# Sums over the target's edges in a graph network kernel: eight places for one-hots in place of four, and a wait of its own for the copy of the weight columns

## The chip, the cores and the metric

The kernel runs on one core of a Trainium2 chip. The metric is the device time of one launch, in microseconds (us). TensorE (PE) multiplies matrices, VectorE (DVE), ScalarE (ACT) and GpSimd (POOL) work on tiles of 128 partitions in the on-chip memory SBUF, SyncE (SP) starts transfers. Each engine runs its own list of instructions; semaphores order them.

## The reference

A graph of 3125 nodes with 128 features and 100000 edges, sorted by target. Four layers follow one another; each gathers rows by an edge's source, weights them, and sums them by the edge's target:

```python
# layer 1: 8 heads; layer 3, twice: 4 heads and loops
agg = jax.ops.segment_sum(alpha[..., None] * v_j, dst, num_segments=n)
# layer 2: one weight for each edge
out = jax.ops.segment_sum(msg, dst, num_segments=n_nodes) + bias
out = jax.ops.segment_sum(alpha[:, :, None] * xl[src], dst, num_segments=n_nodes)
```

with alpha a softmax over the edges of one target. The kernel divides by the sum of the weights after the sum over edges, so with heads the weights themselves are summed too: 8 further columns beside the 128.

## The kernel before

Scores, softmax and projections are stages of their own and are not touched. What is changed is `aggregate` (L1317 on), the sum over the target's edges. It is called four times: "l1g" (8 heads), "l2g" (no heads, one weight for each edge), and "l31g" and "l32g" (4 heads). The rows to be summed were written to DRAM (`scr_spill`) by the stage before.

Edges lie in groups of 128 (one for each partition) times C = 16 columns. Two groups form a turn; M = 26 turns make a sum. A turn has T = 4 steps (k), a step has U = 4 columns of both groups (e = 0, 1). The two columns with the same number in the pair of groups belong to one tile of 128 target nodes. The text counts steps through the whole sum, q = 4m + k. For each step:

- SyncE loads the rows of both halves into VIN (L1461), two transfers of 256 KB, once VectorE has built the step two before (same places).
- VectorE *builds* the messages: one instruction for each half multiplies 128 x 512 values of VIN by the edge's weight and writes them to MSG (L1350 with heads, L1354 without).
- GpSimd writes for each half the *distance* between 0..127 and the label of each edge's target in its tile (L989, called at L1434), 128 x 512, into the place for one-hots.
- ScalarE copies the weight columns into MSG (L1447, with heads), squares the distance (L1448), and takes relu(1 - x) (L1450): 1 where the distance is 0, else 0. That is the one-hot.
- TensorE (L1422) multiplies one-hot and messages, 4 columns times 2 halves into 4 places of PSUM, which gives the sums by target. A float32 matmul shows as two instructions in the trace: 16 in a step.
- VectorE *adds* each of the four results to the accumulator of its tile (L1370), which alternates between SUMS[0] in buffer TT and SUMS[1] in buffer FW. The tile numbers come from registers; VectorE loads 16 of them at the start of each turn (L1003, called at L1359).

VectorE's order in a turn: build step k+1, wait for the matmuls of step k, add step k, for k = 0 to 3, then the loop's end and the next 16 numbers. MSG and VIN have four places, used as `slot(k, e) = (2 * k + e) % T`, so that steps two apart share them. The one-hots use the same four places, in FW. The semaphore `s_sum` counts finished steps of TensorE and starts at 2, so that GpSimd's wait before a distance of step q (`m * T + (k + 1)`) means: the matmuls of step q - 2 are done. ScalarE waits for the distance, and only through it for TensorE.

Of the kernel before, what the change touches and what calls it, by code (L numbers as in the profile page):

```python
# [7 lines left out]
ACT = mybir.ActivationFunctionType  # L8
# [3 lines left out]
P = 128  # L12
N, E, D = 3125, 100000, 128
# [8 lines left out]
U = 4  # L22
# [79 lines left out]
def gnn_kernel(nc, A, out):  # L102
    ctx = ExitStack()
    with ctx:
# [81 lines left out]
        def over(buf, at, shape, dt=F32, parts=P):  # L186

            n = 1
            for s in shape:
                n *= s  # L190
            if dt in (BF16, U16):
                v = buf[0:parts, at:at + (n + 1) // 2].bitcast(dt)[:, 0:n]
            else:
                v = buf[0:parts, at:at + n]
                if dt != F32:
                    v = v.bitcast(dt)
            if len(shape) == 1:
                return v
            names = "abcd"[:len(shape)]
            sizes = {m: s for m, s in zip(names[1:], shape[1:])}  # L200
            return v.rearrange(f"p ({' '.join(names)}) -> p {' '.join(names)}", **sizes)
# [1108 lines left out]

        VIN = over(XT, 0, [T, U, D])
        MSG = over(XT, 2048, [T, U, D + HD])
        OH4 = over(FW, 0, [T, U, P])

        SUMS = over(TT, 0, [NT, D + HD]), over(FW, T * U * P, [NT, D + HD])

        def aggregate(tag, heads, add, eps=0.0):  # L1317
# [8 lines left out]
            loops = heads and not add  # L1326
            landed = 32
            s_oh, s_dist, s_sq = sem(tag + "_oh"), sem(tag + "_dist"), sem(tag + "_sq")
            hot = lambda n: OH4[:, n]
            slot = lambda k, e: (2 * k + e) % T  # L1330
            M = G // 2
            per = T * (2 + U)
# [8 lines left out]
            with sem.block() as block:  # L1341
                @block.vector
                def _(dve):
# [13 lines left out]
                    def turn_of(m, last):  # L1357
                        t = Step(s_v, 0 if last else m, per)
                        tiles = tiles_of(dve, ENG.DVE, bt, m * (2 * C))  # L1359
                        for k in range(T):  # L1360
                            if k < T - 1:
                                build(t, m, k + 1)
                            elif not last:
                                build(t, m + 1, 0)
                            dve.wait_ge(s_sum.sem, m * T + (k + 3))
                            for j in range(U):

                                acc = SUMS[j % 2][:, bass.ds(tiles[k * U + j], 1), 0:W]
                                t.wait_for(dve, t.k - 1)
                                t.inc(dve.tensor_tensor(acc, acc, sums(k)[:, j:j + 1, 0:W], ALU.add))  # L1370
                        return t
# [38 lines left out]

                @block.tensor
                def _(pe):
                    pe.sem_inc(s_sum.sem, 2)  # L1413
                    with pe.Fori(0, M) as m:
                        for k in range(T):

                            pe.wait_ge(s_v.sem, ready(m, k, 1))
                            pe.wait_ge(s_oh.sem, m * (2 * T) + (2 * k + 2))
                            for j in range(U):
                                for e in range(2):  # L1420
                                    n = slot(k, e)
                                    ins = pe.matmul(sums(k)[:, j, 0:W], hot(n)[:, j, :], MSG[:, n, j, 0:W],  # L1422
                                                    start=e == 0, stop=e == 1)
                            ins.then_inc(s_sum.sem, 1)

                @block.gpsimd
                def _(pool):

                    with pool.Fori(0, M) as m:
                        for k in range(T):  # L1430
                            for e in range(2):

                                pool.wait_ge(s_sum.sem, m * T + (k + 1))
                                distance(pool, hot(slot(k, e)), dl, m * (2 * C) + (e * C + k * U)).then_inc(s_dist.sem, 1)  # L1434

                @block.scalar
                def _(act):

                    act.sem_inc(s_sq.sem, 1)
                    with act.Fori(0, M) as m:  # L1440
                        for k in range(T):
                            for e in range(2):
                                n, nth = slot(k, e), 2 * k + e
                                act.wait_ge(s_dist.sem, m * (2 * T) + (nth + 1))

                                if heads:
                                    act.activation(MSG[:, n, :, D:W], head(LA[:, bass.ds(m * 2 + e, 1), k * U:(k + 1) * U, :]), ACT.Copy)  # L1447
                                act.activation(hot(n), hot(n), ACT.Square).then_inc(s_sq.sem, 1)  # L1448
                                act.wait_ge(s_sq.sem, m * (2 * T) + (nth + 2))
                                act.activation(hot(n), hot(n), ACT.Relu, bias=ones[:, 0:1], scale=-1.0)\  # L1450
                                   .then_inc(s_oh.sem, 1)
                    if loops:
                        own = over(XT, 4400, [NT, heads])
                        act.wait_ge(s_own.sem, 1)
                        act.activation(own, own, ACT.Exp, scale=-1.0).then_inc(s_own.sem, 1)
# [747 lines left out]
```

## Time and profile before

| what | value |
|---|---|
| median of three runs | 10171.68 us (10170.67 to 10190.63) |
| profiled execution, its own time | 10165.04 us |
| span of that execution in the trace | 10163.1 us |
| TensorE, VectorE, ScalarE, GpSimd busy | 50%, 69%, 33%, 60% of the span |
| granted TensorE clock, mean | 0.652 of full |

The profile shows one execution, so durations read from it are compared with 10165.04 us, and the span is about 2 us less than the time of the launch. "Busy" is the sum of the instructions' durations, and instructions of one engine can overlap a little. "Idle before, released by" names whose semaphore ended an engine's wait. The clock is in parts of the full 2.4 GHz; 0.5 is 1.2 GHz. The page's own chain of waits covers only the last stretch of the program (layer norm on VectorE), which is not touched.

### The profile page before, as it was taken

To read this page: it belongs to the slowest core of one execution; us is meant where nothing else is said; L and a number is where in the kernel's file an instruction comes from. 1 tells how busy PE (TensorE), PEld (TensorE's weight loads), DVE (VectorE), ACT (ScalarE), POOL (GpSimd) and SP (SyncE) were. 2 spreads that over 40 slices of the span, in tenths; PEclk is the share of its full clock that TensorE was granted. 3 is DMA by queue.
4 is the path that set the end of the run, shared out by engine and by line. 5 is a ranking of instruction groups with operands and counts; after the bars stand their busy time and mean duration, and the time that the engine had idled before them with its cause. 6 is when DMAs were issued, how large, how long until landed. Compare 5 with 4: busy or idle time off the path is not lost. (4 is left out here: it accounts for less than half of the span.)

```text
span 10163.1 us, 132884 instructions
## 1 busy us (share of the span) xinstructions
PE 5060.8 (50%) x26068; PEld 4146.1 (41%) x26069; DVE 7006.0 (69%) x15119; ACT 3317.1 (33%) x7017; POOL 6047.1 (60%) x5966
## 2 busy tenths in 40 slices
PE   0110155555658888464734544463444464444444
PEld 0110134455627666353324443353444354444444
DVE  9969946666736666784226666777777787777778
ACT  5412225555612222482201111461111184111166
POOL 0037767777757777370027775354777565777745
PEclk9555556666656777697956565785555597555578
DMA  0002222222336666251885554242344243444434
GB/s 13 0 19 50 50 51 51 50 50 51 48 59 179 179 180 180 74 159 38 226 222 154 155 154 124 87 129 68 99 100 101 69 149 97 101 101 101 101 98 124
DMA packets 958787, 1027.54 MB, mean 101 GB/s; under 512 B 118102, under 2 KB 715903, under 8 KB 958707
## 3 DMA queue, kind: packets, MB, share of 16 engines
q1 hardware_dynamic: 740819, 586.17, 19.4%
q0 software_dynamic: 187936, 413.32, 18.3%
q10 hardware_dynamic: 29952, 27.28, 0.9%
q14 instruction: 64, 0.52, 0.0%
q8 instruction: 16, 0.26, 0.0%
HBM read 666.25 MB, written 360.04 MB: 101 GB/s over the span
## 5 line engine op out<-in xcount | busy, mean ns | idle before, releaser
L1104 PE MATMUL psum<-sb_qt,sb_fw 128*128 x6688 | 1714.9, 432 | 1784.6 <-DVE sb_xt L993 1762.7
L1104 PEld LDWEIGHTS psum<-sb_qt,sb_fw 128*128 128x128 f32 x6688 | 1459.9, 307 | 2018.9 <-issue 2018.9
L998 POOL DMA_INDIRECT sb_xt<-scr_tab_xl,sb_xt x1664 | 1664.8, 1000 | 709.9 <-issue 488.5
L1153 ACT ACTIVATE sb_fw<-psum 128x512 f32<-128x512 bf16 x840 | 501.4, 597 | 3820.7 <-PE psum L1098 3814.0
L989 POOL TENSOR_TENSOR sb_fw<-sb_iota,sb_dl 128x512 f32<-128x512 bf16 x832 | 1014.4, 1239 | 900.2 <-PEq L1413 485.5
L1422 PE MATMUL psum<-sb_xt,sb_fw 128*128 128x136 f32 (+1 forms) x6656 | 916.4, 295 | 539.2 <-ACT sb_fw L1450 255.3
L998 POOL DMA_INDIRECT sb_xt<-scr_tab_msg,sb_xt x832 | 804.8, 967 | 481.9 <-issue 231.0
L1422 PEld LDWEIGHTS psum<-sb_xt,sb_fw 128*128 128x128 f32 x6656 | 839.5, 200 | 616.9 <-ACT sb_fw L1450 526.1
L998 POOL DMA_INDIRECT sb_xt<-scr_tab_dst,sb_xt x880 | 854.7, 971 | 284.4 <-issue 262.6
L998 POOL DMA_INDIRECT sb_xt<-scr_tab_kv,sb_xt x832 | 810.5, 974 | 284.9 <-issue 228.9
L592 POOL DMA_INDIRECT sb_la<-in_edge_attr,sb_kept x672 | 710.3, 1057 | 284.3 <-issue 219.4
L1350 DVE TENSOR_TENSOR sb_xt<-sb_xt,sb_la 128x512 f32<-128x512 f32 x624 | 601.4, 1004 | 115.7 <-issue 114.2
L985 DVE TENSOR_TENSOR sb_fw<-sb_iota,sb_dl 128x512 bf16<-128x512 bf16 x840 | 581.6, 693 | 58.3 <-issue 46.2
L1450 ACT ACTIVATE sb_fw<-sb_fw,sb_ones 128x512 f32<-128x512 f32 x832 | 600.6, 722 | 27.2
L1074 DVE TENSOR_TENSOR sb_fw<-sb_xt,psum 128x512 f32<-128x512 f32 x416 | 285.6, 687 | 462.7 <-DMA sb_xt<-scr_tab_xl,sb_xt 456.2
L1684 PE MATMUL psum<-sb_xt,sb_fw 128*128 128x130 f32 x1768 | 363.2, 369 | 457.7 <-ACT sb_fw L1729 457.7
L484 PE MATMUL psum<-sb_ident,sb_tt 128*128 128x128 f32 x448 | 108.2, 422 | 962.7 <-DVE sb_tt L454 791.5
L1098 PE MATMUL psum<-sb_ident,sb_fw 128*128 128x128 bf16 x3360 | 495.7, 297 | 141.9 <-DVE sb_fw L985 141.9
L1448 ACT ACTIVATE sb_fw<-sb_fw 128x512 f32<-128x512 f32 x832 | 512.7, 616 | 107.8 <-POOL sb_fw L989 103.2
L1684 PEld LDWEIGHTS psum<-sb_xt,sb_fw 128*128 128x128 f32 x1768 | 311.6, 264 | 508.2 <-DVE sb_acc L1631 271.9
L484 PEld LDWEIGHTS psum<-sb_ident,sb_tt 128*128 128x128 f32 x448 | 86.4, 220 | 984.0 <-DVE sb_tt L454 796.4
L470 ACT ACTIVATE sb_tt<-sb_tt 128x1024 f32<-128x1024 f32 x278 | 293.8, 1057 | 556.4 <-DVE sb_tt L460 502.6
(405 smaller groups left out, 11150.8 us busy)
## 6 DMA issues: line engine op xcount, KB each, us to landing
sb_xt<-scr_spill SPq DMA_DIRECT2D x832, 256.0 KB, 3.2
scr_spill<-sb_xt SPq DMA_DIRECT2D x624, 256.0 KB, 2.4
scr_spill<-sb_tt SPq DMA_DIRECT2D x208, 256.0 KB
scr_tab_msg<-sb_fw SPq DMA_DIRECT2D x50, 1024.0 KB, 5.3
scr_tab_msg<-sb_fw SPq DMA_DIRECT2D x25, 2048.0 KB, 17.1
scr_attr<-sb_la SPq DMA_DIRECT2D x208, 128.0 KB, 1.8
sb_xt<-scr_attr ACTq DMA_DIRECT2D x208, 128.0 KB
sb_xt<-scr_tab_xl,sb_xt POOLq DMA_INDIRECT x1664
```

What stands on the lines that cost most here:

```text
L592: pool.indirect_dma_start(out=ATTRS[:, slot, j, :], out_offset=None, in_=A["edge_attr_64"][:, :], in_offset=bass.IndirectOffsetOnAxis(ap=r ...
L985: return eng.tensor_tensor(to, bc(iota16[:, :], 1, U), bc(labels[:, bass.ds(at, U)], 2, P), ALU.is_equal)
L989: return eng.tensor_tensor(to, bc(iota16[:, :], 1, U), bc(labels[:, bass.ds(at, U)], 2, P), ALU.subtract)
L998: pool.indirect_dma_start(out=ring[:, j, :], out_offset=None, in_=table, in_offset=bass.IndirectOffsetOnAxis(ap=idx[:, j:j + 1], axis=0))\
L1098: m = pe.transpose(turned(b)[:, j, :], OH16[:, b, j, :], ident16[:, :])
L1104: m = pe.matmul(qps(b)[:, j, 0:qw], OHT[:, b, j, :], qt[:, bass.ds(tiles[j], 1), :].rearrange("p a q -> p (a q)"), start=True, stop=True)
L1153: act.activation(OHT[:, b, :, :], turned(b), ACT.Copy).then_inc(s_ohc.sem, 1)
L1350: t.inc(dve.tensor_tensor(MSG[:, n, :, 0:D].rearrange("p a (h c) -> p a h c", h=heads), VIN[:, n, :, :].rearrange("p a (h c) -> p a h c", ...
L1422: ins = pe.matmul(sums(k)[:, j, 0:W], hot(n)[:, j, :], MSG[:, n, j, 0:W], start=e == 0, stop=e == 1)
L1448: act.activation(hot(n), hot(n), ACT.Square).then_inc(s_sq.sem, 1)
L1450: act.activation(hot(n), hot(n), ACT.Relu, bias=ones[:, 0:1], scale=-1.0)\
L1684: m = pe.matmul(sums[:, j, 0:W0], HOT[:, k, j, :], RA[:, k, j, :], start=True, stop=True)
```

## The change

The one-hots get eight places: four in FW as before (`OH4`), and four in TT behind the accumulator (`OH8`), columns 3400 to 5447. Step k of a turn and half e use place 2k + e, so a place is used again after four steps. `s_sum` starts at 4. GpSimd's wait reads as before and now means the matmuls of step q - 4; VectorE's wait before its adds has a number that is larger by 2 and means the same as before. MSG still has four places, so ScalarE's copy of the weight columns gets a wait of its own on `s_sum` (the matmuls of step q - 2), and copy and wait stand ahead of the wait for the distance.

```diff
-        OH4 = over(FW, 0, [T, U, P])
+        OH4, OH8 = over(FW, 0, [T, U, P]), over(TT, NT * (D + HD), [T, U, P])
...
-            hot = lambda n: OH4[:, n]
+            hot = lambda n: OH4[:, n] if n < T else OH8[:, n - T]
...
-                            dve.wait_ge(s_sum.sem, m * T + (k + 3))
+                            dve.wait_ge(s_sum.sem, m * T + (k + 1 + T))
...
-                    pe.sem_inc(s_sum.sem, 2)
+                    pe.sem_inc(s_sum.sem, T)
...
-                                    n = slot(k, e)
-                                    ins = pe.matmul(sums(k)[:, j, 0:W], hot(n)[:, j, :], MSG[:, n, j, 0:W],
+                                    ins = pe.matmul(sums(k)[:, j, 0:W], hot(2 * k + e)[:, j, :], MSG[:, slot(k, e), j, 0:W],
...
                                 pool.wait_ge(s_sum.sem, m * T + (k + 1))
-                                distance(pool, hot(slot(k, e)), dl, m * (2 * C) + (e * C + k * U)).then_inc(s_dist.sem, 1)
+                                distance(pool, hot(2 * k + e), dl, m * (2 * C) + (e * C + k * U)).then_inc(s_dist.sem, 1)
...
                                 n, nth = slot(k, e), 2 * k + e
-                                act.wait_ge(s_dist.sem, m * (2 * T) + (nth + 1))
-
                                 if heads:
+                                    act.wait_ge(s_sum.sem, m * T + (k - 1 + T))
                                     act.activation(MSG[:, n, :, D:W], head(LA[:, bass.ds(m * 2 + e, 1), k * U:(k + 1) * U, :]), ACT.Copy)
-                                act.activation(hot(n), hot(n), ACT.Square).then_inc(s_sq.sem, 1)
+                                act.wait_ge(s_dist.sem, m * (2 * T) + (nth + 1))
+                                act.activation(hot(nth), hot(nth), ACT.Square).then_inc(s_sq.sem, 1)
                                 act.wait_ge(s_sq.sem, m * (2 * T) + (nth + 2))
-                                act.activation(hot(n), hot(n), ACT.Relu, bias=ones[:, 0:1], scale=-1.0)\
+                                act.activation(hot(nth), hot(nth), ACT.Relu, bias=ones[:, 0:1], scale=-1.0)\
                                    .then_inc(s_oh.sem, 1)
```

ScalarE's instructions for step k = 2, both halves, in the first sum. Semaphore numbers are used again from stage to stage and shown by the first name that each had: df_pe is here `s_dist` (distance written), df_v is `s_sq`, rs_v is `s_sum` (matmuls done). Before:

```order
L1447 ISA [waits df_pe]
L1447 ACTIVATE sb_xt<-sb_la 128x4x8
L1448 ACTIVATE sb_fw<-sb_fw 128x512
L1449 REGISTER_ALU
L1450 ACTIVATE sb_fw<-sb_fw,sb_ones 128x512 [waits df_v]
```

and with the change (line numbers are those of the changed file):

```order
L1445 ISA [waits rs_v]
L1445 ACTIVATE sb_xt<-sb_la 128x4x8
L1447 ACTIVATE sb_tt<-sb_tt 128x512 [waits df_pe]
L1448 REGISTER_ALU
L1449 ACTIVATE sb_tt<-sb_tt,sb_ones 128x512 [waits df_v]
```

The copy (`sb_xt<-sb_la`) stood behind the wait for the distance and now stands ahead of it, behind a wait for TensorE; the square took over the wait for the distance, and in this step it works in TT.

GpSimd's distances from step k = 1 to k = 2, before:

```order
L989 ISA [waits rs_v]
L989 TENSOR_TENSOR sb_fw<-sb_iota,sb_dl 128x512
L1433 REGISTER_ALU
L989 ISA [waits rs_v]
L989 TENSOR_TENSOR sb_fw<-sb_iota,sb_dl 128x512
```

and with the change:

```order
L989 ISA [waits rs_v]
L989 TENSOR_TENSOR sb_fw<-sb_iota,sb_dl 128x512
L1432 REGISTER_ALU
L989 ISA [waits rs_v]
L989 TENSOR_TENSOR sb_tt<-sb_iota,sb_dl 128x512
```

Nothing is moved on GpSimd; its wait stands at the same place, and the distances of steps 2 and 3 go to TT.

## Rows read from the trace of the kernel before

**Rows 1.** The page: the sums' matmuls and weight loads, busy, mean ns, idle before.
```profile
L1422 PE MATMUL psum<-sb_xt,sb_fw 128*128 128x136 f32 (+1 forms) x6656 | 916.4, 295 | 539.2 <-ACT sb_fw L1450 255.3
...
L1422 PEld LDWEIGHTS psum<-sb_xt,sb_fw 128*128 128x128 f32 x6656 | 839.5, 200 | 616.9 <-ACT sb_fw L1450 526.1
```

**Rows 2.** Windows: the four sums, first to last instruction.
```profile
4233.20:4587.00 353.80, 221.87 (x1664) 201.12 (x1664) 298.37 (x627) 298.31 (x624) 253.10 (x208) 0.98 0.50 154
6455.80:6840.70 384.90, 249.96 (x1664) 235.23 (x1664) 300.45 (x627) 273.05 (x416) 249.71 (x208) 0.87 0.45 142
8142.90:8497.00 354.10, 222.80 (x1664) 202.05 (x1664) 298.28 (x627) 298.56 (x624) 253.16 (x208) 0.98 0.50 154
9749.20:10105.50 356.30, 221.80 (x1664) 201.05 (x1664) 297.86 (x627) 298.31 (x624) 258.38 (x208) 0.98 0.49 153
```

**Rows 3.** Waits in the first sum: engine, line, waited for: us, times, longest.
```profile
PEld psum L1422 <- ACT sb_fw L1450: 143.0, 102, 2.7
...
PE psum L1422 <- DVE sb_fw L1370: 33.9, 25, 1.6
DVE sb_tt L1370 <- PE psum L1422: 16.6, 28, 2.1
```

**Rows 4.** Timeline, first sum, GpSimd, one turn: start, us, engine, line.
```profile
4371.06 2.04 POOL L989 TENSOR_TENSOR sb_fw<-sb_iota,sb_dl 128x512 f32<-128x512 bf16 x2 [1.02 <-PE psum L1422]
4374.02 2.12 POOL L989 TENSOR_TENSOR sb_fw<-sb_iota,sb_dl 128x512 f32<-128x512 bf16 x2 [0.92 <-PE psum L1422]
```

**Rows 5.** Timeline, the same turn, VectorE: builds L1350, adds L1370.
```profile
4363.35 1.29 DVE L1350 TENSOR_TENSOR sb_xt<-sb_xt,sb_la 128x512 f32<-128x512 f32 x2 [1.46 <-issue]
...
4365.49 2.14 DVE L1350 TENSOR_TENSOR sb_xt<-sb_xt,sb_la 128x512 f32<-128x512 f32 x2
...
4371.12 0.30 DVE L1370 TENSOR_TENSOR sb_tt<-sb_tt,psum 128x136 f32 x1 [0.53 <-PE psum L1422]
...
4372.06 2.19 DVE L1350 TENSOR_TENSOR sb_xt<-sb_xt,sb_la 128x512 f32<-128x512 f32 x2
...
4376.60 0.69 DVE L1350 TENSOR_TENSOR sb_xt<-sb_xt,sb_la 128x512 f32<-128x512 f32 x1 [1.45 <-issue]
```

**Rows 6.** Timeline, the same turn, TensorE.
```profile
4368.76 2.12 PE L1422 MATMUL psum<-sb_xt,sb_fw 128*128 128x136 f32 x16 [1.68 <-ACT sb_fw L1450]
4371.72 2.12 PE L1422 MATMUL psum<-sb_xt,sb_fw 128*128 128x136 f32 x16 [0.84 <-ACT sb_fw L1450]
4375.19 2.12 PE L1422 MATMUL psum<-sb_xt,sb_fw 128*128 128x136 f32 x16 [1.35 <-DVE sb_fw L1370]
```

**Rows 7.** Timeline, short windows: single instructions on GpSimd and VectorE.
```profile
4365.50 1.58 POOL L989 TENSOR_TENSOR sb_fw<-sb_iota,sb_dl 128x512 f32<-128x512 bf16 x1
...
4366.10 1.53 DVE L1350 TENSOR_TENSOR sb_xt<-sb_xt,sb_la 128x512 f32<-128x512 f32 x1
...
4371.06 1.04 POOL L989 TENSOR_TENSOR sb_fw<-sb_iota,sb_dl 128x512 f32<-128x512 bf16 x1 [1.02 <-PE psum L1422]
...
4372.06 1.58 DVE L1350 TENSOR_TENSOR sb_xt<-sb_xt,sb_la 128x512 f32<-128x512 f32 x1
```

**Rows 8.** Groups of the first sum: busy, mean ns, idle before.
```profile
L989 POOL TENSOR_TENSOR sb_fw<-sb_iota,sb_dl 128x512 f32<-128x512 bf16 x204 | 249.1, 1240 | 95.5 <-PE psum L1422 95.5
...
L1350 DVE TENSOR_TENSOR sb_xt<-sb_xt,sb_la 128x512 f32<-128x512 f32 x207 | 200.0, 1007 | 37.7 <-issue 36.2 <-DMA sb_xt<-scr_spill 1.5
```

**Rows 9.** DMA issues of that sum's loads, KB each, us to landing.
```profile
sb_xt<-scr_spill SPq DMA_DIRECT2D x156, 256.0 KB, 3.1
```

**Rows 10.** Timeline, second sum: GpSimd, VectorE, TensorE.
```profile
6562.68 4.48 POOL L989 TENSOR_TENSOR sb_fw<-sb_iota,sb_dl 128x512 f32<-128x512 bf16 x4 [3.09 <-PE psum L1422]
...
6565.26 2.44 DVE L1354 TENSOR_TENSOR sb_xt<-sb_xt,sb_qt 128x512 f32<-128x512 f32 x2 [1.55 <-issue]
...
6567.84 5.46 PE L1422 MATMUL psum<-sb_xt,sb_fw 128*128 128x128 f32 x32 [3.55 <-DVE sb_xt L1354]
6574.64 2.05 PE L1422 MATMUL psum<-sb_xt,sb_fw 128*128 128x128 f32 x16 [1.34 <-DVE sb_fw L1370]
```

More of the change, by code:

```diff
@@ L1443, in _ @@
                                 n, nth = slot(k, e), 2 * k + e
+                                if heads:
+                                    act.wait_ge(s_sum.sem, m * T + (k - 1 + T))
+                                    act.activation(MSG[:, n, :, D:W], head(LA[:, bass.ds(m * 2 + e, 1), k * U:(k + 1) * U, :]), ACT.Copy)
                                 act.wait_ge(s_dist.sem, m * (2 * T) + (nth + 1))
-                                if heads:
-                                    act.activation(MSG[:, n, :, D:W], head(LA[:, bass.ds(m * 2 + e, 1), k * U:(k + 1) * U, :]), ACT.Copy)
-                                act.activation(hot(n), hot(n), ACT.Square).then_inc(s_sq.sem, 1)
+                                act.activation(hot(nth), hot(nth), ACT.Square).then_inc(s_sq.sem, 1)
                                 act.wait_ge(s_sq.sem, m * (2 * T) + (nth + 2))
-                                act.activation(hot(n), hot(n), ACT.Relu, bias=ones[:, 0:1], scale=-1.0)\
+                                act.activation(hot(nth), hot(nth), ACT.Relu, bias=ones[:, 0:1], scale=-1.0)\
                                    .then_inc(s_oh.sem, 1)
```

## The prediction, before the run

> **What bounds the stage now.** I read the page first. the largest share of TensorE's idle time before the sums' matmuls and weight loads ends with ScalarE's last pass for a one-hot, L1450 [rows 1]. Then the stretches: the change touches only the four sums, 354, 385, 354 and 356 us long [rows 2]. That is 1449 us of 10163; all else stays as it is. A sum has 104 steps, in 26 turns of four. With about 8 us of preamble (two memsets, first builds) taken off, a turn is (353.8 - 8) / 26 = 13.3 us in three sums and (384.9 - 8) / 26 = 14.5 us in the second, the one without weight columns.
>
> Then who waits for whom in the first sum: TensorE's loads for ScalarE 143 us, TensorE for VectorE 34 us, VectorE for TensorE only 17 us [rows 3]. So there is a ring: matmuls of step q-2 end, GpSimd writes two distances, ScalarE turns the last into one-hots, TensorE starts step q. The timeline gives its size. Matmuls end at 4370.88 (4368.76 + 2.12), GpSimd runs 4371.06 to 4373.10, and ScalarE and TensorE follow until 4377.3 (4375.19 + 2.12): 6.4 us for two steps [rows 4, 6]. This is the wait that the change takes away.
>
> But VectorE is nearly as tight. In a turn it idles 0.53 us for TensorE and 1.45 us at the loop's end, where it loads 16 tile numbers [rows 5]. The rest is adds and builds, and the builds are stretched: a pair takes 1.29 us where GpSimd is quiet, 2.14 and 2.19 us where it works [rows 5]. One at a time, this is a strict alternation. GpSimd's distance that is issued at 4365.50, when a build has just begun, lasts 1.58 us, to 4367.08, and the second build, issued at 4366.10, lasts to 4367.63, which is 0.55 us after the distance ends [rows 7]. An undisturbed distance takes 1.04 us [rows 7], and two take 2.04 [rows 4], so one can start every 1.00; an undisturbed build pair, 1.29 us, lets the next instruction start after 1.20, 0.60 a build. So a distance and a build never overlap; whichever asked first goes first. The average build is 1007 ns and the average distance 1240 ns [rows 8], so both engines lose to each other all the time.
>
> The Trainium skill (SBUF — State Buffer, section SBUF: two separate sides) says the same in a rule: VectorE with two inputs in SBUF and GpSimd share a port pair that is an exclusive lock for the whole instruction. By it eight places for one-hots cannot shorten a turn below the lock's own work, and it gives no order to two claims that come together, on which the sum below hangs.
>
> **The change, part by part.** (1) Eight places for one-hots: GpSimd writes the distances of step q after the matmuls of q-4, not q-2. It adds no work; 208 distances per sum stay. It still does exactly two distances each time a step's matmuls end. What goes is TensorE's wait for ScalarE. (2) The copy's own wait: ScalarE may copy the weight columns of step q after the matmuls of q-2, and the square and the one-hot of q are queued behind it. From there ScalarE needs two times 1.4 us (298 us for 208 in rows 2), TensorE 2.12: about 5.3 us for two steps, under the 6.4 of now, and under VectorE's time below. I cost it at nothing, hidden by VectorE's builds; without that cover it would hold a turn at 10.6 us. One more wait per copy, some 0.05 us on an engine with 2.87 us of work in a step of 3.3, is hidden too; not hidden, it would be at most 624 x 0.05 = 31 us. (3) The places of steps 2 and 3 lie in TT instead of FW: same shapes, so nothing. (4) The loads of edge rows: issued at the build's end, landing in 3.1 us [rows 9]; the shortest time from a build to the same half's next use below is 3.4 us. Hidden.
>
> So what is late next? VectorE, with the lock. I lay out one turn of a sum with weight columns by the rules just read, from the start of its first build, in us: a distance 1.04 alone (the next can start after 1.00) and 0.90 once a build has ended; a build 0.55 once a distance has ended, a free pair 1.20; four adds 0.94, from 4371.12 to 4372.06 [rows 5]; 2.12 of matmuls; GpSimd starts 0.18 and VectorE's adds 0.23 after the matmuls' end [rows 4 to 6]; matmuls 0.13 after the build, which ended at 6567.70 before matmuls at 6567.84 [rows 10].
> Matmuls of step 0 ended at -0.5. Distance to 0.70, build 1.25, distance 2.15, build 2.70. Matmuls of step 1 from 2.83 to 4.95. Adds to 3.5, free pair to 4.8. Matmuls of step 2 from 5.0 to 7.15. Adds of step 1 from 5.18 to 6.12; GpSimd began at 5.13 and asks for its second distance at 6.12 too. In this trace such a tie goes to GpSimd: its second distance is due at 4372.06 (4371.06 + 1.00) and so is the build; the two distances take no more than 2.04 and the build 1.58 where 0.69 is free [rows 4, 7]. So distance to 7.16, build 7.71, distance 8.61, build 9.16. Matmuls of step 3 from 9.29 to 11.41. Adds to 10.0, pair to 11.28. Matmuls of step 4 from 11.45 to 13.57. Adds from 11.64, then loop end, 2.43 from the adds' start: 14.1. The matmuls of step 4 ended 0.5 before that, so the turn repeats itself: **14.1 us where it is 13.26 now**, from 4363.35 to 4376.60 [rows 5], +0.85. Before, TensorE's lateness held GpSimd back so that it reached the port after the turn's first two builds, which ran undisturbed; now it is at the port when VectorE comes.
>
> The second sum supports this. It has no copy, so a shorter ScalarE part, narrower adds (128 for 136 columns), and yet it is 31 us longer: GpSimd takes four distances in a run and TensorE stands 3.55 us for one pair of builds [rows 10]. Its ring is already looser. There I get 13.7 us with the clock up and 14.6 with it down once a turn (step 1's matmuls late by 0.9, and VectorE with them). It is mostly so already (clock 0.87 of full, rows 2), so I take the middle, 14.15 for 14.5.
>
> Start of a sum: the first matmuls of step 2 no longer wait 2.5 us for one-hots, but GpSimd's four extra distances meet the first builds: bounds -2.5 and +2, I take -1 each.
>
> **Sum**: 3 x 26 x 0.85 = +66, second sum 26 x -0.35 = -9, starts -4: +53 us. The profiled execution took 10165.0 us, so 10218; the median of the runs is 6.6 above it: **10225 us**.
>
> **Rivals.** (a) Faster. If VectorE wins the tie at 6.12, the same schedule gives 13.03 a turn, since matmuls then end just before a turn begins and its first build is free: -0.23 x 78 = -18, second sum -20, starts -4: 10130. It decides by which of two claims some hundredths apart comes first. For it: a claim 0.01 ahead is enough, since the build pair of 4365.49 went ahead of the distance of 4365.50 [rows 5, 7]; against it: the tie at 4372.06 [rows 7]. Further down lies the lock itself, 8 x 1.00 + 8 x 0.60 = 12.8 us a turn, which gives 10172 - 36 - 44 - 4 = 10088. (b) No change, 10152 to 10192: turns alternate between 13.0 and 14.1, or the ring was never more than one of two equal bounds. For it: VectorE loses just 0.53 us in a turn to TensorE, so there is little to win. (c) Slower still, by the clock. In my turn TensorE idles from -0.5 to 2.83, 3.3 us, against 1.68 now [rows 6]. In the second sum a pause of 3.55 was followed by 5.46 us for two steps, where one alone takes 2.05 [rows 10]: the clock was at 1.2 GHz for a part of them, and it is at 0.87 of 2.4 GHz over that sum against 0.98 over the others [rows 2]. If each turn's pause does this, step 1's matmuls end 0.9 later, the adds with them, and the turn is 14.95: +1.69 x 78 = +132, second sum 0, 10300. The Trainium skill (TensorE: Matmul & The Clock Gate, section Why this matters for your kernels) warns against idle gaps between bursts of matmuls for this reason; by it (c) would be the rule. The trace agrees in its second sum. I keep it a rival because the delayed matmuls also move GpSimd's claim, and one such turn in my schedule came out at 14.1 and left the next one at 13.0 to 13.6.
>
> **Chances.** Forecast 0.42, (c) 0.16, (b) 0.13, (a) 0.29. Within 0.2% (20 us) is what a measurement can't tell from no change. Slower by more 0.58, same 0.13, faster 0.29. The range goes from below (a) to (c): 10115 to 10300.
>
> **What would show it.** Right: TensorE's idle time before the sums' matmuls is ended by VectorE's builds, not ScalarE; distances average above 1240 ns or builds above 1007; first builds of a turn take over 2 us; granted clock of the first, third and fourth sum under 0.98; turns of 14 us. Wrong: turns of 13.0 with the first pair near 1.3 us; or ScalarE still ends TensorE's waits, which would mean that the copy's wait holds the one-hots.

## The result, and the profile after

| | us |
|---|---|
| before, median of its runs beside the changed kernel | 10175.19 |
| changed, median of four runs | 10247.92 (10239.44 to 10251.15) |
| ratio of changed to before | 1.0067, 95% interval 1.005 to 1.0085 |
| profiled execution of the changed kernel, its time and its span | 10239.44, 10237.6 |

Slower by 0.67%, some 73 us where 53 were forecast. The windows view puts all of it into the four sums [rows 2]. After the times stand the busy times of TensorE, its weight loads, VectorE, ScalarE and GpSimd, then the granted clock:

```profile
4231.80:4597.80 366.00, 239.02 (x1664) 220.95 (x1664) 298.40 (x626) 289.02 (x624) 272.14 (x208) 0.92 0.48 149
6471.50:6867.60 396.10, 250.26 (x1664) 234.77 (x1664) 316.31 (x627) 272.21 (x416) 259.42 (x208) 0.87 0.43 138
8169.60:8536.90 367.30, 236.11 (x1664) 217.64 (x1664) 302.38 (x627) 288.96 (x624) 266.76 (x208) 0.93 0.47 149
9787.20:10180.00 392.80, 246.39 (x1664) 229.30 (x1664) 318.97 (x627) 289.30 (x624) 258.61 (x208) 0.91 0.44 139
```

366.0, 396.1, 367.3 and 392.8 us where 353.8, 384.9, 354.1 and 356.3 stood: +12, +11, +13 and +37, together +73. The granted clock of the first, third and fourth sum was 0.98 and is 0.92, 0.93 and 0.91 of 2.4 GHz. The same rows show two different losses. In the first sum VectorE is busy for as long as before (298.40 us for 298.37) and TensorE for 17 us longer (239.02 for 221.87): that is the clock. In the second and fourth VectorE is busy for 16 and 21 us longer (316.31 for 300.45, 318.97 for 297.86): its builds are stretched further by GpSimd, and in the fourth TensorE's clock comes on top.

The page's groups of the sums' matmuls, which answer to [rows 1]; there is one for one-hots in FW and one for those in TT. Then the waits in the first sum, which answer to [rows 3], behind a line of the kernel before that [rows 3] leaves out:

```profile
L1421 PE MATMUL psum<-sb_xt,sb_fw 128*128 128x136 f32 (+1 forms) x3328 | 521.7, 319 | 426.2 <-DVE sb_xt L1350 270.4
...
L1421 PE MATMUL psum<-sb_xt,sb_tt 128*128 128x136 f32 (+1 forms) x3328 | 461.8, 295 | 131.1 <-DVE sb_xt L1350 99.3
```

```profile
PE psum L1422 <- ACT sb_fw L1450: 86.7, 75, 2.5
```

```profile
PE psum L1421 <- DVE sb_xt L1350: 115.5, 75, 3.5
PEld psum L1421 <- ACT sb_tt L1449: 100.7, 51, 3.7
...
DVE sb_tt L1370 <- PE psum L1421: 28.8, 28, 2.1
```

ScalarE ended 87 us of TensorE's waits before its matmuls in the first sum; now VectorE's builds end 115 us of them, and ScalarE 1 us. (The 34 us that [rows 3] give to VectorE's adds were ScalarE's too, in the turn that [rows 6] show: the one-hot there ended at 4375.14, the matmuls began at 4375.19.) The weight loads' line still names ScalarE, but that is the view's choice among several semaphores: for the matmuls at 4409.95 in the turn below, the last one-hot was written at 4407.59 and the build ended at 4409.82. VectorE's own waits for TensorE have grown, 17 to 29 us. The wait that was to go is gone, and others stand in its place.

A turn of the first sum and the one behind it, on GpSimd, VectorE and TensorE (start, us, engine, line; answers to [rows 4 to 7]):

```profile
4407.75 2.97 POOL L989 TENSOR_TENSOR sb_fw<-sb_iota,sb_dl 128x512 f32<-128x512 bf16 x2 [0.54 <-PE psum L1421]
...
4426.93 2.58 POOL L989 TENSOR_TENSOR sb_fw<-sb_iota,sb_dl 128x512 f32<-128x512 bf16 x2 [1.53 <-PE psum L1421]
```

```profile
4407.68 2.14 DVE L1350 TENSOR_TENSOR sb_xt<-sb_xt,sb_la 128x512 f32<-128x512 f32 x2 [1.46 <-issue]
...
4413.93 0.30 DVE L1370 TENSOR_TENSOR sb_tt<-sb_tt,psum 128x136 f32 x1 [1.97 <-PE psum L1421]
...
4422.37 2.14 DVE L1350 TENSOR_TENSOR sb_xt<-sb_xt,sb_la 128x512 f32<-128x512 f32 x2 [1.46 <-issue]
...
4426.98 0.29 DVE L1370 TENSOR_TENSOR sb_tt<-sb_tt,psum 128x136 f32 x1 [0.34 <-PE psum L1421]
...
4427.92 2.14 DVE L1350 TENSOR_TENSOR sb_xt<-sb_xt,sb_la 128x512 f32<-128x512 f32 x2
...
4435.46 0.69 DVE L1350 TENSOR_TENSOR sb_xt<-sb_xt,sb_la 128x512 f32<-128x512 f32 x1 [1.45 <-issue]
```

```profile
4409.95 3.75 PE L1421 MATMUL psum<-sb_xt,sb_fw 128*128 128x136 f32 x16 [2.38 <-DVE sb_xt L1350]
...
4424.64 2.12 PE L1421 MATMUL psum<-sb_xt,sb_fw 128*128 128x136 f32 x16 [2.37 <-DVE sb_xt L1350]
4426.78 2.12 PE L1421 MATMUL psum<-sb_xt,sb_tt 128*128 128x136 f32 x16
```

The second of them, from 4422.37 to 4435.46, takes 13.09 us, less than the 13.26 of before. The first, from 4407.68 to 4422.37, takes 14.69. They differ in one thing: at 4409.95 TensorE's first matmuls after its pause of 2.38 us take 3.75 us, not 2.12, so VectorE waits 1.97 us for them and not 0.34. The granted clock of the two turns, and of two like them in the fourth sum:

```profile
4407.70:4422.40 14.70, 9.83 (x64) 9.24 (x64) 11.28 (x25) 11.11 (x25) 10.47 (x8) 0.88 0.46 140
4422.40:4435.50 13.10, 8.46 (x64) 7.68 (x64) 11.31 (x25) 11.11 (x25) 10.51 (x8) 1.00 0.51 163
9901.90:9917.50 15.60, 9.87 (x64) 9.28 (x64) 12.13 (x24) 11.10 (x25) 9.98 (x9) 0.89 0.41 134
9917.50:9931.50 14.00, 8.46 (x64) 7.68 (x64) 12.12 (x24) 11.08 (x25) 9.96 (x9) 1.00 0.47 151
```

The fourth sum has 15.6 and 14.0 us for them. There even the turn at the full clock is slow, by something else:

```profile
9901.86 2.48 POOL L989 TENSOR_TENSOR sb_fw<-sb_iota,sb_dl 128x512 f32<-128x512 bf16 x2 [0.54 <-PE psum L1421]
```

```profile
9901.90 3.00 DVE L1350 TENSOR_TENSOR sb_xt<-sb_xt,sb_la 128x512 f32<-128x512 f32 x2 [1.57 <-issue]
```

```profile
9905.03 3.70 PE L1421 MATMUL psum<-sb_xt,sb_fw 128*128 128x136 f32 x16 [3.34 <-DVE sb_xt L1350]
...
9920.64 2.12 PE L1421 MATMUL psum<-sb_xt,sb_fw 128*128 128x136 f32 x16 [3.34 <-DVE sb_xt L1350]
```

GpSimd claims the port at 9901.86, VectorE's first build of the turn is issued at 9901.90, 0.04 us later, and the pair takes 3.00 us. In the first sum VectorE was at 4407.68 and GpSimd at 4407.75, and the pair took 2.14. So TensorE pauses 3.34 us instead of 2.38 in nearly every turn of the fourth sum. By the starts of VectorE's loads of tile numbers, the mean of the 25 full turns is 13.83, 15.06, 13.88 and 14.90 us in the four sums, where it was 13.29, 14.49, 13.31 and 13.40.

### The profile page after: what moved, and what is told of

Same layout as the page of the kernel before. It is cut to its first block and busy times, and to the rows that moved or that the text cites. A ratio compares the mean times of both kernels' runs of the same rounds, so it can differ in the third digit from the quotient of the medians.

```text
span 10237.6 us, 133196 instructions
## 1 busy us (share of the span) xinstructions
PE 5100.2 (50%) x26068; PEld 4199.8 (41%) x26069; DVE 7048.6 (69%) x15119; ACT 3287.0 (32%) x7017; POOL 6090.4 (59%) x5966
## 5 line engine op out<-in xcount | busy, mean ns | idle before, releaser
L989 POOL TENSOR_TENSOR sb_fw<-sb_iota,sb_dl 128x512 f32<-128x512 bf16 x416 | 533.8, 1304 | 841.4 <-PEq L1413 485.0
L1421 PE MATMUL psum<-sb_xt,sb_fw 128*128 128x136 f32 (+1 forms) x3328 | 521.7, 319 | 426.2 <-DVE sb_xt L1350 270.4
L1350 DVE TENSOR_TENSOR sb_xt<-sb_xt,sb_la 128x512 f32<-128x512 f32 x624 | 625.8, 1042 | 115.9 <-issue 115.6
L1421 PEld LDWEIGHTS psum<-sb_xt,sb_fw 128*128 128x128 f32 x3328 | 476.5, 222 | 467.2 <-ACT sb_tt L1449 224.3
L989 POOL TENSOR_TENSOR sb_tt<-sb_iota,sb_dl 128x512 f32<-128x512 bf16 x416 | 525.8, 1283 | 69.8 <-PE psum L1421 68.4
L1421 PE MATMUL psum<-sb_xt,sb_tt 128*128 128x136 f32 (+1 forms) x3328 | 461.8, 295 | 131.1 <-DVE sb_xt L1350 99.3
L1683 PEld LDWEIGHTS psum<-sb_xt,sb_fw 128*128 128x128 f32 x1768 | 310.5, 263 | 509.3 <-DVE sb_acc L1630 268.4
L1421 PEld LDWEIGHTS psum<-sb_xt,sb_tt 128*128 128x128 f32 x3328 | 432.2, 204 | 160.0 <-ACT sb_tt L1449 97.2
```

Of the source, the lines that this page charges most:

```text
L989: return eng.tensor_tensor(to, bc(iota16[:, :], 1, U), bc(labels[:, bass.ds(at, U)], 2, P), ALU.subtract)
L1350: t.inc(dve.tensor_tensor(MSG[:, n, :, 0:D].rearrange("p a (h c) -> p a h c", h=heads), VIN[:, n, :, :].rearrange("p a (h c) -> p a h c", ...
L1421: ins = pe.matmul(sums(k)[:, j, 0:W], hot(2 * k + e)[:, j, :], MSG[:, slot(k, e), j, 0:W], start=e == 0, stop=e == 1)
L1683: m = pe.matmul(sums[:, j, 0:W0], HOT[:, k, j, :], RA[:, k, j, :], start=True, stop=True)
```

## The experiments

All are read against the kernel before in runs on the same chip, with medians of 10155.9 us (e1 to e4), 10161.93 (e5, e7, e8, e10) and 10159.08 (e9, e11, e12); so kernels of different groups are compared by their ratios.

### e1: GpSimd behind step q-2 again, all else as changed

```diff
-                                pool.wait_ge(s_sum.sem, m * T + (k + 1))
+                                pool.wait_ge(s_sum.sem, m * T + (k + 3))
```

> The changed kernel with one number put back: GpSimd writes the distances of step q after the matmuls of q-2 again; eight places, the places in TT and the copy's own wait stay. Theory 1 (the loss comes from where GpSimd's claims on the shared port fall once TensorE no longer waits for one-hots, and from TensorE's longer pauses): turns of 13.26, 14.5, 13.3 and 13.4 us as before, total within 0.2% of before, about 10175. Theory 2 (the copy's own wait or the places in TT cost): stays near the changed kernel, about 10248.

Measured: 10176.54 us, 1.0026 of before (1.0012 to 1.0041). Most of the loss is gone with this one number, but not all, and the turns are not those of before. The profiled execution took 10199.97, above the median, and its sums look like this:

```profile
4235.60:4612.60 377.00, 246.88 (x1664) 229.69 (x1664) 300.69 (x625) 299.60 (x624) 248.47 (x208) 0.90 0.48 145
...
8167.20:8515.00 347.80, 221.68 (x1664) 201.06 (x1664) 297.78 (x626) 298.73 (x624) 264.36 (x208) 0.98 0.52 157
9759.60:10140.50 380.90, 243.32 (x1664) 225.74 (x1664) 302.52 (x626) 298.64 (x624) 250.40 (x208) 0.92 0.47 143
```

The third sum, 347.8 us, is quicker than before's 354.1, with turns of 13.05; the first and the fourth have a clock of 0.90 and 0.92 and, but for their last turns, turns between 13.4 and 15.4. Ten runs lie between 10157 and 10230. What is left of the change here is the copy ahead of the wait for the distance and the places in TT, so one of these, or nothing but a start that differs from one execution to the next, puts a sum into one pattern or the other; which of them it is was not tested. Theory 1 holds for the larger part; its claim that the turns of before come back falls.

### e2: the copy behind the wait for the distance

```diff
+                                act.wait_ge(s_dist.sem, m * (2 * T) + (nth + 1))
                                 if heads:
                                     act.wait_ge(s_sum.sem, m * T + (k - 1 + T))
...
-                                act.wait_ge(s_dist.sem, m * (2 * T) + (nth + 1))
```

> The changed kernel with ScalarE's copy and its wait behind the wait for the distance, as the copy stood before. Theory 1: ScalarE is covered, so nothing changes, about 10248 within 0.2%. Theory 2 (one-hots held back by the copy's wait): also no change, since the wait stays in the queue ahead of the square; only if the copy's place matters by itself does the time fall by more than 20 us.

Measured: 10228.62 us, 1.0073 (1.0056 to 1.0089). The changed kernel has 1.0067. With eight places the copy's place costs nothing that can be measured. The copy's wait for TensorE is in both kernels, so this run does not price the wait.

### e3: matmuls in TensorE's pause

```diff
                             ins.then_inc(s_sum.sem, 1)
+                            if k == 0:
+                                for j in range(6):
+                                    pe.matmul(sums(1)[:, j % U, 144:256], ident[:, :], iota[:, 0:112], start=True, stop=True)
```

> The changed kernel with six further float32 matmuls of 112 columns after step 0 of each turn, into columns of PSUM that nothing reads; they take about 1.6 us and lie in the pause of 2.4 to 3.3 us before step 1. Theory 1a (the clock's falls are most of the loss in the first and third sum): no falls, turns of 13.06 us in the first sum where 13.83 is the mean now, 14.0 in the second and fourth; sum -20 x 2 (first, third) -26 -23 = about -85, so 10160. Theory 1b (the port alone, whatever the clock): stays within 20 us of 10248.

Measured: 10188.8 us, 1.0028 (1.0017 to 1.0039): TensorE does more work and the kernel is 0.4% quicker than the changed one.

```profile
4230.60:4585.00 354.40, 262.37 (x1960) 244.50 (x1960) 298.01 (x620) 288.55 (x624) 268.39 (x208) 0.95 0.52 154
6458.70:6843.00 384.30, 268.45 (x1976) 252.60 (x1976) 316.16 (x623) 271.30 (x416) 256.89 (x208) 0.92 0.47 142
8144.70:8499.00 354.30, 260.86 (x1965) 242.59 (x1966) 299.54 (x622) 288.99 (x624) 269.06 (x208) 0.96 0.51 154
9751.30:10139.00 387.70, 278.07 (x1976) 261.92 (x1976) 316.77 (x622) 289.30 (x624) 258.01 (x208) 0.91 0.47 141
```

The clock is 0.95, 0.92, 0.96 and 0.91, where it was 0.92, 0.87, 0.93 and 0.91, and the first three sums lose 12 us each against the changed kernel, the fourth 5. In the first and third sum most turns now take 13.05 to 13.10 us. The falls get fewer, not none (6 for 12 in the first sum): the six matmuls leave a pause of about 2.0 us in front of step 1 in the fourth sum, where the clock hardly moved. The clock is a part of the loss, and this run does not size it in full. The expected 85 us were not reached; by the ratios it is about 40.

### e4, e5: GpSimd's claims gated by VectorE's builds

Instead of waiting for the matmuls of q-4, a distance waits until the builds of step q-2 are done; VectorE has then waited for those matmuls, so eight places are still needed and enough. The first turn is written out.

```diff
-                    with pool.Fori(0, M) as m:
+                    for k in range(T):
+                        for e in range(2):
+                            if k >= 2:
+                                pool.wait_ge(s_v.sem, start + (k - 3) * (2 + U) + 2)
+                            distance(pool, hot(2 * k + e), dl, e * C + k * U).then_inc(s_dist.sem, 1)
+                    with pool.Fori(0, M - 1) as m:
...
-                                pool.wait_ge(s_sum.sem, m * T + (k + 1))
+                                pool.wait_ge(s_v.sem, m * per + (per + start + (k - 3) * (2 + U) + 2))
```

> The changed kernel with GpSimd's distances of step q gated by VectorE's builds of step q-2 and no longer by TensorE's matmuls of q-4 (which that implies). A distance then starts when a pair of builds has ended, runs beside the adds, and the second one lies between the two builds of the next pair. Theory 1 (what matters is where the claims fall): adds 0.94, wait 0.1, build 0.55, distance 0.90, build 0.55 make 3.04 us a step, and at the turn's end the second distance lies in the pause: 4 x 3.04 + 1.49 - 0.90 = 12.8 us a turn in all four sums, with TensorE pausing about 1 us and at most 2.5 at the turn's end; -1.05 x 26, -2.3 x 26, -1.1 x 26 and -2.1 x 26 against the changed kernel: about 10080. Rival (eight places help no more than four, VectorE's own work decides): 10170 to 10200.

Measured: 10124.93 us, 0.9968 (0.9957 to 0.9979). Quicker than before, in all four sums turns of 13.3 to 13.4 us, alike to 0.03 us but for the first and last, and the clock at 0.98. Nearly all of the gain over the kernel before lies in the second sum, 354.6 us for 384.9; the other three are 1 to 2 us shorter. So this gate takes the loss away, but gives the sums with weight columns next to nothing. And 13.3 is not 12.8. On GpSimd and VectorE:

```profile
4404.59 2.48 POOL L989 TENSOR_TENSOR sb_fw<-sb_iota,sb_dl 128x512 f32<-128x512 bf16 x2 [0.74 <-DVE sb_xt L1350]
```

```profile
4402.05 2.36 DVE L1350 TENSOR_TENSOR sb_xt<-sb_xt,sb_la 128x512 f32<-128x512 f32 x2
...
4405.24 2.39 DVE L1350 TENSOR_TENSOR sb_xt<-sb_xt,sb_la 128x512 f32<-128x512 f32 x2
```

The builds end at 4404.41 and the distance starts at 4404.59, so it ends at about 4405.63, 0.4 us after VectorE wants to build again at 4405.24. The pair takes 2.39 us: a step is 3.2 and not 3.04.

In e5 the gate is the first of the two builds (`+ 1` for `+ 2` in both waits).

> As the run gated by VectorE's builds, but a distance of step q may start when the first build of step q-2 has ended, not the second: the claim then lies behind the second build and is served when that ends. Theory 1 (only where the claims on the port fall matters): the first distance ends 0.90 us after the builds, beside adds of 0.91; build 0.55, distance 0.90, build 0.55: 2.9 us a step where 3.2 were measured for the gate behind both builds, 12.2 to 12.5 us a turn where 13.3 were: about 85 us under that run, 0.992 of before. Rival (VectorE's turn is bounded by something else, or ScalarE's 2.8 us a step with its wait for TensorE binds): stays above 13 us a turn.

Measured: 10061.83 us, 0.9904 (0.9887 to 0.992). The claim now lies behind the second build, turns take 12.64 to 12.76 us, all alike but for the first and last, and the clock is at 0.98; 12.2 to 12.5 were expected:

```profile
4232.90:4568.80 335.90, 221.61 (x1664) 201.35 (x1664) 293.95 (x626) 294.12 (x624) 273.54 (x208) 0.98 0.55 162
6438.50:6776.00 337.50, 214.07 (x1664) 194.97 (x1664) 291.35 (x626) 275.09 (x416) 273.22 (x208) 0.98 0.55 162
8078.00:8414.00 336.00, 222.46 (x1664) 202.21 (x1664) 293.64 (x626) 294.10 (x624) 272.92 (x208) 0.98 0.55 162
9661.30:10000.40 339.10, 222.66 (x1664) 202.42 (x1664) 293.85 (x626) 294.19 (x624) 272.94 (x208) 0.98 0.55 161
```

Between the changed kernel (1.0067), e4 (0.9968) and e5 (0.9904) no work was changed, only when GpSimd may ask.

### e10: GpSimd's first claim in a turn some 0.2 us later

```diff
                                 pool.wait_ge(s_sum.sem, m * T + (k + 1))
+                                if k == 0 and e == 0:
+                                    for _ in range(3):
+                                        pool.sem_inc(s_late.sem, 1)
```

> The changed kernel with three semaphore increments, some 0.1 us, ahead of GpSimd's first distance of each turn, and nothing else. In the fourth sum GpSimd's claim came 0.04 us ahead of VectorE's first build of the turn, in the first sum 0.07 us behind it. Theory 1a (the order of these two claims decides between a turn of 14.0 and one of 13.06 us at the full clock): in the fourth sum the first builds of a turn take 2.14 us in place of 3.00, TensorE pauses 2.4 instead of 3.34 us, and the sum gets some 20 to 25 us shorter; total 20 to 40 us under the changed kernel. Rival (the difference of the sums has another cause): no change, or the 0.1 us is added to each turn, +10 us.

Measured: 10189.57 us, 1.0026 (1.0012 to 1.0039), 0.4% under the changed kernel by three instructions more. A turn's start in the fourth sum:

```profile
9911.46 2.14 DVE L1351 TENSOR_TENSOR sb_xt<-sb_xt,sb_la 128x512 f32<-128x512 f32 x2 [1.58 <-issue]
...
9911.65 1.40 POOL L989 TENSOR_TENSOR sb_fw<-sb_iota,sb_dl 128x512 f32<-128x512 bf16 x1 [0.77 <-PE psum L1422]
```

```profile
4233.00:4602.00 369.00, 239.47 (x1664) 221.39 (x1664) 299.80 (x623) 288.96 (x624) 264.79 (x208) 0.92 0.50 148
6473.00:6841.00 368.00, 230.93 (x1664) 213.76 (x1664) 299.14 (x627) 274.03 (x416) 268.84 (x208) 0.92 0.49 148
8141.70:8508.00 366.30, 238.02 (x1664) 219.73 (x1664) 299.01 (x627) 288.86 (x623) 267.02 (x208) 0.93 0.49 149
9753.90:10129.00 375.10, 243.34 (x1664) 225.86 (x1664) 302.54 (x627) 288.86 (x623) 263.67 (x208) 0.91 0.48 145
```

VectorE at 9911.46, GpSimd at 9911.65, and the pair takes 2.14 us. GpSimd starts 0.41 us after the matmuls' end (9909.12 + 2.12) and not 0.18, so the delay was 0.23 us where 0.1 was expected. The second and the fourth sum, which had this loss, fall from 396.1 to 368.0 and from 392.8 to 375.1 us; the first and third, which had not, stay at 369.0 and 366.3. That is what theory 1a named, a little smaller in the fourth sum (18 us for 20 to 25) and with the second sum on top. The falls of the clock stay (0.91 to 0.93), and with them turns of 14.5 and more.

### e7, e8: the load of tile numbers behind the turn's first builds

```diff
-                        tiles = tiles_of(dve, ENG.DVE, bt, m * (2 * C))
                         for k in range(T):
...
                                 build(t, m + 1, 0)
+                            if k == 0:
+                                tiles = tiles_of(dve, ENG.DVE, bt, m * (2 * C))
```

On the changed kernel:

> The changed kernel with VectorE's load of 16 tile numbers moved behind the builds of the turn's first step, so that it runs while the builds do; GpSimd's waits as in the change. Theory 1 (eight places give time back where VectorE has it, and the turn's pause causes both TensorE's long pause and the clock's falls): no pauses of TensorE over 2 us in most turns, clock near 1, 12.4 us a turn; 104 turns x (14.4 - 12.4) = about 200 us under the changed kernel, 10040 or 0.988 of before. Rival (the falls come from the port, not from the turn's end): under 100 us gained.

Measured: 10011.55 us, 0.9852 (0.9836 to 0.9869), below the 0.988 that was expected.

On the kernel before:

> The kernel before (four places) with the same move of the load. Theory 1: with four places the ring of TensorE, GpSimd and ScalarE, 6.4 us for two steps, holds a turn at 12.9 us; so 0.4 us less in 78 turns and up to 1.6 in 26: 0.992 to 0.994 of before, and slower than the changed kernel with the same move by 50 us. Rival (the ring is no bound, eight places are worth nothing): both come out within 20 us of each other.

Measured: 10088.49 us, 0.9927 (0.991 to 0.9944). Here four places hold a turn at 12.94 us in the first, third and fourth sum, close to the ring's size (two times 6.43 is 12.86), and ScalarE's one-hots end TensorE's waits again. VectorE has no slack there either: it waits 7 us for TensorE in the whole first sum. With eight places it is 77 us quicker: the change that cost 0.7% with VectorE's pause is worth 0.8% without it. The execution of e7 that was profiled took 10067.72, the other four 10004 to 10012, so its first sum may not be typical, but it shows that two patterns are open to this kernel too:

```profile
4233.80:4598.00 364.20, 238.68 (x1664) 220.80 (x1664) 316.82 (x626) 288.91 (x624) 251.50 (x208) 0.92 0.50 150
6467.50:6790.00 322.50, 214.18 (x1664) 195.05 (x1664) 307.03 (x627) 274.51 (x416) 287.23 (x208) 0.98 0.57 169
...
9684.20:10008.50 324.30, 222.42 (x1664) 202.16 (x1664) 308.95 (x627) 294.33 (x624) 274.96 (x208) 0.98 0.57 168
```

In the second and fourth sum the clock is at 0.98 and turns take 12.0 to 12.1 us; in the first it is at 0.92, and turns of 12.92 and 14.5 alternate. There the turn's end costs VectorE only 0.24 us, and TensorE still pauses 2.2 to 2.5 us, 35 times in that sum, behind build pairs of 3.03 us. So the pause at the turn's end is not the only thing that lets the clock fall; the part of theory 1 that says so holds for the other pattern alone.

### e9: both on the changed kernel

The gate of e5 and the load of e7.

> Both helpers on the changed kernel: distances of step q may start when the first build of step q-2 has ended, and the load of tile numbers runs behind the turn's first builds. Theory 1: the port's own work is left, 8 distances and 8 builds a turn, 0.90 + 0.55 each, 11.6 us, or what was seen in the regular turns of the load moved alone, 12.04 us, but now in every turn of all four sums and with the clock up: 104 x 12.0 against 104 x 12.7 of the gate alone, about 9985, 0.983 of before. Rival (ScalarE with 2.87 us a step and its wait for TensorE binds once VectorE is quicker): 12.5 us a turn or more, 10040.

Measured: 9997.76 us, 0.9838 (0.9822 to 0.9854), the best version of this study that computes the right sums: 161 us under before. Turns take 12.0 to 12.1 us in all four sums, one like the other but for the first and last. Its four runs lie between 9991 and 10003 us, four of e7's five between 10004 and 10012 and the fifth at 10068: by the ratios the gate adds 14 us to the load, but the two intervals overlap, so this is not shown; nor do four executions show that the time near 10068 cannot come up here.

### e11, e12: half of the distance, before and changed

GpSimd writes two of a step's four columns, so that two of four are summed with wrong one-hots; all other engines do their full work.

```diff
+        def half_distance(eng, to, labels, at):
+            return eng.tensor_tensor(to[:, 0:U // 2], bc(iota16[:, :], 1, U // 2), bc(labels[:, bass.ds(at, U // 2)], 2, P), ALU.subtract)
```

> The kernel before with GpSimd's distance over two of a step's four columns only (the other half of each place keeps what was there, so two of four columns are summed with wrong one-hots); ScalarE, TensorE and VectorE do all their work. A distance takes about 0.55 us. Theory 1 (port): the builds lose less, and the ring shrinks from 6.4 to about 5.4 us for two steps: 10.8 to 11.2 us a turn, some 2.3 x 78 + 3.5 x 26 = 270 us less than before.

> The changed kernel with the same halved distances. Theory 1 (the change loses only by what GpSimd takes from VectorE at the port, and by the pauses that this makes for TensorE): with half the claim the sign turns; VectorE's own 10.1 us a turn and TensorE's 8.5 are left, 10.3 to 10.8 us a turn, so 10 to 60 us under the halved kernel before. Rival (eight places in TT, or the copy's wait, cost by themselves; or the clock falls whatever the port does): slower than the halved kernel before by 50 us or more, as unhalved.

Measured: 10074.62 us (0.9917, 0.99 to 0.9933) and 9996.23 us (0.9836, 0.9819 to 0.9852). The groups of the first sum, before and changed:

```profile
L1353 DVE TENSOR_TENSOR sb_xt<-sb_xt,sb_la 128x512 f32<-128x512 f32 x208 | 138.7, 705 | 37.7 <-issue 37.7
L992 POOL TENSOR_TENSOR sb_fw<-sb_iota,sb_dl 128x256 f32<-128x256 bf16 x208 | 133.4, 662 | 330.5 <-PE psum L1425 193.0 <-PEq L1416 137.6
```

```profile
L1353 DVE TENSOR_TENSOR sb_xt<-sb_xt,sb_la 128x512 f32<-128x512 f32 x208 | 147.9, 747 | 39.9 <-issue 37.7 <-DMA sb_xt<-scr_spill 0.9
...
L992 POOL TENSOR_TENSOR sb_fw<-sb_iota,sb_dl 128x256 f32<-128x256 bf16 x104 | 78.6, 776 | 227.7 <-PEq L1416 137.6 <-PE psum L1424 90.2
```

The sign turns: with half the claim on the port the changed kernel is 78 us under its pair, where it was 73 above. Both gained less than I expected (270 us, and 10.3 to 10.8 us a turn; 12.42 and 11.83 were seen), so the sizes of that expectation were wrong, its order was right. The builds, 705 and 747 ns on average where they took 1007 and 1004, are near their undisturbed 690.

## Why the prediction was right, and where it was not

**What bounds the stage** held. TensorE waited for ScalarE; that wait went, and VectorE with the port was next. With four places and the load moved, e8 has a turn of 12.94 us, near the ring's 12.86, and e12 shows that with less on the port eight places pay.

**A distance and a build exclude each other, and who asks first goes first.** Shown by e10, where 0.23 us changes 18 to 28 us a sum, and by e4 and e5. The Trainium skill (SBUF — State Buffer, section SBUF: two separate sides) has it as an exclusive lock; the traces agree in each pair of 2.14 and 3.00 us. The prices 0.90 and 0.55 us add up to 11.6 us a turn (8 x 0.90 + 8 x 0.55, an estimate), and e9's regular turn is 12.04. The 12.8 us that rival (a) gave as the lock's own work were too high: they took the prices of each engine alone, 1.00 and 0.60.

**The turn of 14.1 us** is the step that failed, in all sums, and where 14.0 was measured it was luck. The schedule has two losses in one turn: a first pair of 2.70 us, and the tie at 6.12, of which it says "In this trace such a tie goes to GpSimd". At that tie, the first build behind the adds of step 1, VectorE came first in 92 of the 100 full turns:

```profile
4427.92 0.69 DVE L1350 TENSOR_TENSOR sb_xt<-sb_xt,sb_la 128x512 f32<-128x512 f32 x1
```

```profile
9923.89 0.68 DVE L1350 TENSOR_TENSOR sb_xt<-sb_xt,sb_la 128x512 f32<-128x512 f32 x1
```

GpSimd's second distance was due 1.00 us after its first, at 4427.93 and 9923.93, so VectorE was 0.01 and 0.04 us ahead and its build ran undisturbed. The forecast's own numbers say the same: GpSimd begins at 5.13, so it asks at 6.13 and VectorE at 6.12. In the first sum the turn is then the 13.03 of rival (a); 13.06 was seen. In the fourth sum rival (a)'s other half failed, that the turn's first build is then free: the loop's end takes VectorE 1.57 us there and 1.46 in the first sum, so GpSimd is 0.04 us ahead at the turn's start, and the first pair takes 3.00 us. The fourth pair, which the schedule has free at 1.28, takes 2.17. So the fourth sum's 14.0 is near 14.1, and its pause of 3.34 near 3.3, from other terms than those of the schedule. Where the tie did go to GpSimd at the full clock, mostly in the third sum, turns of 13.5 and 13.65 us alternate, the first with the tie and the second with a first pair of 2.7. The two losses came in one turn only once in the second sum and once in the fourth, in turns of 14.3 and 14.5.

**The clock.** I held it a rival at 0.16. It is what makes the first sum slower, and most of the third: turns at the full clock are 13.06 in the first, under the 13.26 of before (in the third also 13.5 to 13.7), and most of those with a fall 14.5 to 14.7. In the fourth the two losses add up: 7 of 25 turns are at the full clock, at about 14.03 for 13.37, which would be +17 us over the sum; the other 20 of its 37 come with the falls. These two are estimates from the turns of one execution. In the first sum's 356 us of matmuls the trace has 12 stretches at 1.2 GHz, where before had none. A fall costs 1.6 us, 14.69 for 13.09; rival (c) had 0.85 for it, on top of my 14.1, and in every turn. That it comes in only about half of the turns of the first and third sum, and after pauses of 2.4 us and not only of 3.3, is what I had not. The Trainium skill (TensorE: Matmul & The Clock Gate, section Why this matters for your kernels) warns of pauses between bursts; the trace agrees that a pause goes before each fall, and it shows nearly as many pauses of the same length with none: 23 of 2.2 to 2.4 us in the first sum, and 12 falls.

**So the sum was near by luck, in good part.** Forecast +22 a sum in the first, third and fourth and -9 in the second; measured +12, +13, +37 and +11. In the second I took the middle between full clock and a fall each turn, 14.15; it came out at 15.06, with pairs of 2.95 us at the turn's start, much as in the fourth, and the clock still at 0.87. Even its turns at the full clock take 13.9 us, not 13.7, and TensorE pauses over 3 us 24 times, where it was 7 times before. Errors of both signs cancelled, and the total of 73 lies between the forecast and rival (c).

**The copy's own wait at nothing** fits the trace, though no run has eight places without that wait. In the turn from 4422.37 ScalarE's copy waits 1.59 us for TensorE, and the last one-hot behind it is written at 4429.77, before the build that the same matmuls need ends at 4430.06. So it is hidden, but with only 0.3 us to spare. e2 shows that the copy's place costs nothing with eight places; whether it does in e1 was not tested. The edge rows: no wait of a build for a transfer shows in the changed first sum. The places in TT: in e12 they have no price that outweighs the gain.

What stays open: which claim falls where in the second sum before the change, what changes the order of two claims that come within 0.04 us of each other from one turn to the next, and why the clock falls in one pause of 2.4 us and not in the next of the same length. And how much of the 73 us is clock and how much port was not separated in full, since e3 did not stop the falls.

## What to carry to other kernels

Where two engines exclude each other at a port, more buffers for one of them do not only remove a wait, they move its claims; gate them at the moment when the other has just used the port (e5), not at the moment when the space comes free. Before deepening a ring, look at what the waiting engine will meet next, and take the fixed pause out first: moving a load of registers behind the builds was worth 0.7% alone, and together with the deeper ring 1.5%. A pattern that repeats to 0.01 us can rest on an order of two claims 0.04 us apart; a range should then hold both patterns.

## What was not expected of the hardware

Three semaphore increments on GpSimd made a kernel of 10250 us about 40 us quicker (1.0026 for 1.0067 of before). The same program seems to fall into different patterns in one execution and the next (only one execution of each was traced): e1's ten runs spread over 73 us and e7's five over 64, where e5's four spread over 4. VectorE's load of 16 registers, 1.1 us in the trace, runs beside a build that was issued ahead of it: with the load behind the builds the pause "issue" at the turn's end fell from 1.46 us to 0.24 us ahead of the next builds. In e9:

```profile
4403.80 1.91 DVE L1350 TENSOR_TENSOR sb_xt<-sb_xt,sb_la 128x512 f32<-128x512 f32 x2 [0.24 <-issue]
```
